# Own PSUM banks for the patch embeddings, an earlier order of the first loads, and the first group's closing chain at the end of the attention phase

### What does this kernel compute?

```python
tokens = patches @ W.T + b                       # (4, 196, 588) -> 128, then a class token and positions
h = concat([tokens + pos, txt], axis=1)          # (4, 709, 128)
x = layernorm(h)
# attention, 8 heads of 16, relative bias, then MLP with gelu
q, k, v = split(x @ w_qkv + b_qkv)
attn = softmax(q @ k.T * 0.25 + bias)
x1 = layernorm(x + (attn @ v) @ w_out + b_out, ln1_g, ln1_b)
h = h + layernorm(x1 + gelu(x1 @ w_mlp1 + b_mlp1) @ w_mlp2 + b_mlp2, ln2_g, ln2_b)
# mixture of 8 LSTM experts, 2 chosen per token; the time axis of the LSTM is the batch (4 steps)
n2 = layernorm(h)
top_vals, top_idx = top_k(n2 @ router_w + router_b, 2)
for each expert e:                                # input masked to the tokens that chose it
    gates = x_t @ Wi[e] + h_prev @ Wh[e] + b[e]
    c = sigmoid(f) * c + sigmoid(i) * tanh(g); hidden = sigmoid(o) * tanh(c)
    out[e] = hidden @ Wo[e] + bo[e]
h = h + sum of the two chosen experts, weighted by softmax(top_vals)
```

### What does the change do?

In front: each batch's embedding gets PSUM places that no other batch uses (batch 1 in bank 1, batch 2 in bank 6, batch 3 in bank 7), so that the wait for the read of an earlier batch falls away. The transposes of the normalised tokens alternate between banks 2-3 and 0-1. The fourth embedding stands behind the transposes of batch 0. Positions and their addend are loaded on ScalarE's queue behind the patches of batch 0, no longer on SyncE's queue ahead of text 0; text 2 is loaded before the projection weights, and the row vectors are loaded to 90 partitions and earlier. GpSimd spreads the queries of batch 0 ahead of the own rows of batch 2.

At the join: group 0's third residual moves from tile slot 26 to 24, its scaling to slot 23; its third norm, the transposes of it and their copy stand at the end of the front block. The last copy, sum, inversion and normalising of the attention stand in the second block, behind unit 0 on TensorE, and so do the route of group 0 and the whole chain of group 1, spread over later units than before.

```diff
@@ tokens_psum, turn banks @@
-            first = (0, 2 * BANK, 3 * BANK)[t] if b == 0 else (b % 2) * BANK + t * HID
+            first = (0, 2 * BANK, 3 * BANK)[t] if b == 0 else (None, 1, 6, 7)[b] * BANK + t * HID
+        def turn_banks(b):
+            return ps[:, 2 * BANK:4 * BANK] if b == 0 else ps[:, 0:2 * BANK]
@@ sync queue @@
-            sp.dma_start(pos, d["pos"]).then_inc(S["vectors_early"], 16)
-            sp.dma_start(add, d["add"]).then_inc(S["vectors_early"], 16)
             load_text(sp, 0)
             sp.dma_start(keep["ident"][:], d["ident"]).then_inc(S["ident_in"], 16)
             load_text(sp, 1)
+            load_text(sp, 2)
+            sp.dma_start(keep["rows"][0:NQ, :], every_partition(d["rows"], NQ, ROWS_N)).then_inc(S["rows_in"], 16)
             sp.dma_start(s["w_qkv"][:], d["w_qkv"]).then_inc(S["qkv_in"], 16)
...
-            load_text(sp, 2)
             load_text(sp, 3)
-            sp.dma_start(keep["rows"][:], every_partition(d["rows"], ROWS_N)).then_inc(S["rows_in"], 16)
@@ scalar queue @@
             act.dma_start(patches[0:LAST_ROWS, 0, PCH - 1, :], d["patches"][0][0:LAST_ROWS, PCH - 1, :]).then_inc(patches_in[0], 16)
+            act.dma_start(pos, d["pos"]).then_inc(S["vectors_early"], 16)
+            act.dma_start(add, d["add"]).then_inc(S["vectors_early"], 16)
             for b in range(1, B):
                 load_patches(act, b)
@@ scalar, front @@
             copy_tokens(0)
             apply(1)
+            apply(2)
+            copy_tokens(1)
             act.wait_ge(S["cols_in"], 16)
             keep_dense(0)
-            apply(2)
-            copy_tokens(1)
...
+            keep_turned(act, keep, C, closing_bank, 0)
@@ gpsimd, front @@
+            spread_queries(0)
             keep_own(2)
-            spread_queries(0)
             keep_own(3)
@@ vector, front @@
             text_stats(3)
+            apply(2)
             sum_tokens(3)
             dve.wait_ge(S["cols_in"], 16)
             low_dense(0)
-            apply(2)
             low_dense(1)
...
                 if n == 23:
                     second_residual(dve, c, C, closing_bank, 0)
-                if n == 26:
+                    scale_residual(dve, keep, c, C, 0)
+                if n == 24:
                     third_residual(dve, keep, c, C, 0)
-            dve.wait_ge(loads["closing"], 16 * 8)
-            normalise(dve, B * GROUPS - 1)
+            third_norm(dve, keep, c, C, 0)
@@ tensor, front @@
-                    if b >= 2:
-                        pe.wait_ge(S["tokens_read"], b - 1)
...
-            for b in range(B):
+            for b in range(3):
                 embed(b)
             turn_dense(0)
+            embed(3)
+            turn_dense(1)
             project_dense(0)
-            turn_dense(1)
             project_dense(1)
...
+            turn_tokens(pe, keep, C, closing_bank, 0, c["n2"], 2, C["n2_turned"])
@@ scalar, experts @@
-            keep_turned(act, keep, C, bank5, 0)
-            choice_weights(act, c, C, 0)
+            copy_out(act, keep, C, ps, LAST)
             for u in range(U):
-                if u == 1:
+                if u == 2:
+                    choice_weights(act, c, C, 0)
+                if u == 5:
                     scale_tokens(act, keep, c, C, bank7, 1)
...
-                if u == 2:
-                    keep_routes(act, keep, C, bank6, 0)
+                if u == 4:
+                    keep_routes(act, keep, C, bank5, 0)
+                if u == 6:
                     gelu(act, keep, c, C, bank7, 1, 0)
                     gelu(act, keep, c, C, bank4, 1, 1)
@@ vector, experts @@
-            third_norm(dve, keep, c, C, 0)
-            first_residual(dve, keep, c, C, bank7, 1)
-            choose_experts(dve, keep, c, C, bank6, 0)
-            first_norm(dve, c, C, 1)
-            lay_out_routes(dve, keep, c, C, 0)
+            invert(dve, keep, C, ps, LAST)
+            normalise(dve, keep, C, LAST)
             for u in range(U + 1):
                 if u >= 1:
                     hidden(u - 1)
+                if u == 1:
+                    choose_experts(dve, keep, c, C, bank5, 0)
+                if u == 2:
+                    first_residual(dve, keep, c, C, bank7, 1)
+                if u == 3:
+                    lay_out_routes(dve, keep, c, C, 0)
+                if u == 4:
+                    first_norm(dve, c, C, 1)
@@ tensor, experts @@
-            project(pe, keep, C, bank7, 1)
-            turn_tokens(pe, keep, C, bank5, 0, c["n2"], 2, C["n2_turned"])
-            route(pe, keep, C, bank6, 0)
+            pe.wait_ge(C["n2T_ready"], 1)
             for u in range(U + OUTPUT_LAG[-1]):
...
+                if u == 0:
+                    sums(pe, keep, C, ps, LAST)
+                    route(pe, keep, C, bank5, 0)
                 if u == 1:
+                    pe.wait_ge(C["att_ready"], GROUPS * B)
+                    project(pe, keep, C, bank7, 1)
+                if u == 3:
+                    turn_routes(pe, keep, c, C, bank5, 0)
+                if u == 4:
                     turn_tokens(pe, keep, C, bank7, 1, c["x1n"], 3, C["x_turned"])
-                if u == 2:
-                    turn_routes(pe, keep, c, C, bank6, 0)
+                if u == 5:
                     mlp_inner(pe, keep, c, C, bank7, 1, 0)
                     mlp_inner(pe, keep, c, C, bank4, 1, 1)
-                if u == 4:
+                if u == 7:
                     mlp_outer(pe, keep, c, C, bank7, 1)
```

More of the change, by code:

```diff
@@ L84, in starts, with every_partition @@
     return [round(c * (T - NQ) / (CORES - 1)) for c in range(CORES)]
-def every_partition(ap, n):
-    return bass.AP(tensor=ap.tensor, offset=0, ap=[[0, P], [1, n]])
+def every_partition(ap, rows, n):
+    return bass.AP(tensor=ap.tensor, offset=0, ap=[[0, rows], [1, n]])
 def allocate(nc, ctx, spec, prefix):
@@ L168, in side_by_side, with copy_out, sums, invert @@
     return bank[0:rows, 0:BG * n].rearrange("p (b c) -> p b c", b=BG)
+TURN, AV = 4 * BANK, 6 * BANK
+LAST = B * GROUPS - 1
+def copy_out(act, keep, C, ps, gi):
+    act.wait_ge(C["av_psum"], gi + 1)
+    if gi >= 2:
+        act.wait_ge(C["att_ready"], gi - 1)
+    act.activation(keep["oT"][:, gi % 2, :], ps[:, AV:AV + NQ], ACT.Copy).then_inc(C["oT_ready"], 1)
+def sums(pe, keep, C, ps, gi):
+    pe.wait_ge(C["oT_ready"], gi + 1)
+    pe.matmul(ps[:, AV + P:AV + P + NQ], keep["head_sum"][:], keep["oT"][:, gi % 2, :], start=True, stop=True).then_inc(C["sum_psum"], 1)
+def invert(dve, keep, C, ps, gi):
+    dve.wait_ge(C["sum_psum"], gi + 1)
+    if gi >= 1:
+        dve.wait_ge(C["o_scaled"], gi)
+    dve.reciprocal(keep["inv"][:], ps[:, AV + P:AV + P + NQ]).then_inc(C["inv_ready"], 1)
+def normalise(engine, keep, C, gi):
+    b, g = divmod(gi, GROUPS)
+    o = keep["oT"][:, gi % 2, :]
+    engine.wait_ge(C["inv_ready"], gi + 1)
+    engine.tensor_tensor(o, o, keep["inv"][:], ALU.mult).then_inc(C["o_scaled"], 1)
+    engine.wait_ge(C["o_scaled"], gi + 1)
+    engine.tensor_scalar(keep["att"][:, g, b, :], o, keep["b_v"][:, g:g + 1], None, ALU.add).then_inc(C["att_ready"], 1)
 def project(pe, keep, S, bank, gr):
@@ L299, in third_residual @@
     ins.then_inc(S["y_scaled"], 1)
+def third_residual(dve, keep, c, S, gr):
+    n = 3 * gr + 1
+    dve.wait_ge(S["rstd_ready"], n + 1)
     dve.wait_ge(S["y_scaled"], gr + 1)
@@ L431, in front_phase @@
         CUT = BANK // P
-        turn_banks, kq_banks, v_banks = (ps[:, n * BANK:(n + 2) * BANK] for n in (2, 4, 6))
-        TURN, AV = 4 * BANK, 6 * BANK
+        kq_banks, v_banks = (ps[:, n * BANK:(n + 2) * BANK] for n in (4, 6))
         closing_bank = ps[:, 7 * BANK:8 * BANK]
@@ L533, in _ @@
             stack_keys(1)
-            sp.dma_start(s["head_sum"][:], d["head_sum"]).then_inc(loads["closing"], 16)
+            sp.dma_start(keep["head_sum"][:], d["head_sum"]).then_inc(loads["closing"], 16)
             for name in ("b_v", "w_out", "w_mlp1", "w_mlp2", "router_w", "pick", "iota"):
@@ L638, in copy_turned @@
                 if n >= 2 * G_TILES and n % G_TILES == 0:
-                    act.wait_ge(S["av_psum"], n // G_TILES - 1)
+                    act.wait_ge(C["av_psum"], n // G_TILES - 1)
                 act.activation(probs_at(n, 0), turned_at(0), ACT.Copy).then_inc(S["turned_act"], 1)
[L642 to L649, removed]
+            for n in range(N + TURN_LAG + 1):
+                if n >= TURN_LAG + 1:
                     copy_turned(n - TURN_LAG - 1)
@@ L659, in _ @@
                     read_piece(n)
-                if n >= G_TILES + TURN_LAG + 1 and (n - TURN_LAG - 1) % G_TILES == 0:
-                    copy_out((n - TURN_LAG - 1) // G_TILES - 1)
+                if G_TILES + TURN_LAG + 1 <= n <= N + TURN_LAG and (n - TURN_LAG - 1) % G_TILES == 0:
+                    copy_out(act, keep, C, ps, (n - TURN_LAG - 1) // G_TILES - 1)
                 if n == 19:
@@ L735, in _ @@
             pool.wait_ge(loads["closing"], 16 * 8)
-            normalise(pool, 0)
```

(37 more changed lines are left out.)

54 lines of the change are left out of this document (22 added, 32 removed).

### What did one profiled run look like?

The page is one execution under the profiler, slowest core; times in us unless marked ns, Lnnn a source line. Parts: engine busy times, 40 slices in busy tenths (PEclk is TensorE's granted clock), DMA queues, the critical chain, the costliest instruction groups (busy, mean ns, idle before and its releaser), DMA issues. The chain is left out here.

```text
span 193.3 us, 4432 instructions; the slowest of 8 cores (191.0 to 193.3 us)
## 1 busy us (share of the span) xinstructions
PE 166.2 (86%) x1503; PEld 148.8 (77%) x1503; DVE 123.8 (64%) x443; ACT 115.4 (60%) x314; POOL 76.4 (40%) x164
## 2 busy tenths in 40 slices
PE   0993988677799899999895999779799999999993
PEld 0993976565777788978774899669598888999991
DVE  4006775294674778796666823786979799955343
ACT  0200318786685587659840699837488778756561
POOL 0022866762501084124132242673736355334231
PEclk9997599999999999999999559999999999999999
DMA  6999993477630369940000000000000000000000
GB/s 173 249 303 285 224 302 117 123 177 157 155 112 3 81 175 280 288 203 3 0 3 0 0 5 0 2 0 3 0 0 0 5 13 0 3 0 10 3 0 21
DMA packets 7272, 16.81 MB, mean 87 GB/s; under 512 B 1746, under 2 KB 3426, under 8 KB 6994
## 3 DMA queue, kind: packets, MB, share of 16 engines
q1 hardware_dynamic: 6290, 14.11, 26.1%
q10 hardware_dynamic: 960, 2.43, 4.3%
HBM read 13.44 MB, written 0.18 MB: 70 GB/s over the span
## 5 line engine op out<-in xcount | busy, mean ns | idle before, releaser
L1207 ACT ACTIVATE e_gate<-ps,k_b 128x181 f32<-128x181 f32 (+3 forms) x120 | 39.1, 379 | 15.9 <-PE ps L1406 14.4
L1406 PE MATMUL ps<-k_n2T,k_Wi 128*128 128x90 f32 (+1 forms) x240 | 43.9, 281 | 0.0
L1406 PEld LDWEIGHTS ps<-k_n2T,k_Wi 128*128 128x128 f32 x240 | 40.2, 205 | 0.2
L1405 PE MATMUL ps<-e_start,k_Wh 128*128 128x181 f32 (+1 forms) x128 | 33.1, 341 | 2.6 <-DVE e_start L1311 2.6
L900 PE MATMUL ps<-f_w_tok,f_shared 128*128 128x128 f32 (+5 forms) x120 | 19.2, 339 | 8.3 <-DMA f_shared<-in_patches 5.3
L900 PEld LDWEIGHTS ps<-f_w_tok,f_shared 128*128 128x128 f32 (+5 forms) x120 | 18.8, 216 | 8.5 <-DMA f_w_tok<-in_tok_W 5.2
L1266 POOL TENSOR_TENSOR e_ig<-e_gate 128x181 f32<-128x181 f32 (+2 forms) x24 | 11.4, 476 | 32.4 <-ACT e_gate L1207 32.4
L1405 PEld LDWEIGHTS ps<-e_start,k_Wh 128*128 128x128 f32 x128 | 19.3, 191 | 5.1 <-DVE e_start L1311 3.4
L656 ACT ACTIVATE f_logits<-f_logits,f_top 120x709 f32<-120x709 f32 x18 | 16.0, 890 | 11.5 <-DVE f_top L834 11.4
L1005 PE MATMUL ps<-f_kS,f_q_hi 128*120 128x512 f32 (+1 forms) x48 | 17.5, 366 | 1.3 <-DVE f_top L834 0.9
L834 DVE CUSTOM_DVE_ANT_0 f_logits<-ps,f_bias 120x709 f32<-120x709 f32 x18 | 15.9, 893 | 3.6 <-issue 3.6
(11 more groups left out here) (155 smaller groups left out, 357.6 us busy)
## 6 DMA issues: line engine op xcount, KB each, us to landing
k_Wi<-in_Wi SPq DMA_DIRECT2D x1, 2048.0 KB, 10.0
k_Wh<-in_Wh SPq DMA_DIRECT2D x1, 2048.0 KB, 16.9
f_bias<-in_bias SPq DMA_DIRECT2D x6, 332.3 KB, 15.5
f_shared<-in_patches ACTq DMA_DIRECT2D x3, 574.0 KB, 10.0
k_Wh<-in_text SPq DMA_DIRECT2D x4, 384.0 KB, 14.2
f_kS<-f_k_hi SPq DMA_DIRECT2D x8, 177.5 KB, 2.8
f_kS<-f_k_lo SPq DMA_DIRECT2D x8, 177.5 KB, 3.0
k_w_mlp<-in_w_mlp SPq DMA_DIRECT2D x2, 256.0 KB, 4.2
```

The source lines that it names most:

```text
L1207: act.activation(gate(u, g), gate_psum(u, g), ACT.Tanh if g == GG else ACT.Sigmoid, bias=keep["b"][:, UNITS[u][1], g:g + 1]).then_inc(S["g ...
L1405: pe.matmul(out, keep["Wh"][:, e, cols], begin(u, H), start=True, stop=False)
L1406: ins = pe.matmul(out[:, 0:x.shape[1]], keep["Wi"][:, e, cols], x, start=st == 0, stop=True)
```

### How long did it take before?

| | us |
|---|---|
| median of 3 runs | 195.74 |
| the profiled execution, its own time | 195.39 |
| span of its slowest core, on which the rows below are | 193.3 |
| TensorE busy | 166.2 (86%) |
| VectorE busy | 123.8 (64%) |
| ScalarE busy | 115.4 (60%) |
| GpSimd busy | 76.4 (40%) |
| first 49 matmuls of the embedding, from 7.73 us on | 6.79 |
| text of batch 0 landed, VectorE starts on it | at 15.97 |
| positions summed on GpSimd | from 13.23 to 14.22 |
| ScalarE busy between 105 and 120 us (2.70 + 4.08 + 4.79) | 11.57 |
| TensorE busy between 100 and 105 us | 2.69 |

### Faster or slower?

The kernel now needs 8.4% more time.

The kernel after takes 212.87 us (median of 4 runs, 211.92 to 213.89) for 195.65 us before (median of 4 runs): a ratio of 1.0837, 95% interval 1.0785 to 1.0889. It is slower by 17.2 us. In some executions one die runs slower at a lower granted clock; the ratios and their intervals leave such executions out, and where too few others remain, only the median and the spread of all are given. The profiled execution took 211.92 us, and its slowest core spans 210.1 us (the 8 cores 203.4 to 210.1 us).

The account below looks back on a forecast made before the run. Two stretches were taken to set the time: the front up to the first scores, and the join from attention to experts. Gains 4.3 + 4 + 1 - 1 = 8.3 us, so 195.7 - 8.3 = 187.4 us, between 183.5 and 191.5 us.

Parts of the forecast that it names:

- The front: Start to first scores: own banks remove TensorE's embedding wait, batch 0's turn goes earlier; scores near 34.3 us, 4.3 us gained.
- way to the other side: Patches 2 and 3 land later, so the front gives nothing; group 1's later chain delays the stages by the join's gain: 195 us.
- The row of 49 matmuls: Front embedding on TensorE: 60 matmuls for batches 2 and 3 took 9.92 us, although 49 matmuls before took 6.79 us.
- The join: Last attention values to unit 0 of the experts: only a transpose and a copy left, about 1.2 us; 4 us gained.
- The clock: TensorE's granted clock, 0.50 between 110 and 115 us, should stay up without the near-idle gap before it; 1 us gained.
- Group 1's chain may hold up the second stage: Expert units: group 1's chain, now inside them, may delay the second stage, which began at 121.90 us; 1 us taken off.

### Why was the prediction wrong?

The forecast was 187.4 us, faster with a chance of 0.86; the kernel took 212.87 us.

**Main cause.** TensorE now reaches the closing steps of the token path before VectorE, GpSimd and ScalarE have their inputs. Its matmuls run in the order of its list, so the expert units behind such a step wait with it, and behind several of these waits TensorE runs at the low clock for some microseconds. In the kernel before, VectorE laid out group 1's routes in unit 11 and TensorE turned them in unit 12, and waited 0.8 us for them. After the change both stand in unit 12. TensorE gets there right after issuing unit 12, VectorE only after the hidden state of unit 11, and the layout is a chain of small steps from 148.72 to 151.78 us: TensorE waits 3.36 us, no unit is issued, ScalarE waits 1.83 us for the next gates and GpSimd 5.84 us. With nothing but the second half of these steps moved late in the kernel before, it went from 195.75 to 203.95 us (ratio 1.0386, interval 1.0337 to 1.0435), nearly all of it between the first matmul of expert step 1 and that of step 2 (34.02 us for 26.92, mean of eight cores). That is half of the 17.2 us, shown by a run that moved nothing else: there TensorE waited 2.07 us for the last norm and 3.36 us for the routes, as in the changed kernel (1.90 and 3.36). The Trainium skill, in "TensorE: Matmul & The Clock Gate", section "Step-by-step: what each phase is for", says that only weight loads are pulled ahead and matmuls keep program order; the trace agrees, no matmul of unit 13 starts before that wait of 3.36 us ends.

**The other half, in the first eight units.** Unit 0 to step 1 grew by 10.2 us (14.05 to 24.29, mean of eight cores). On the slowest core TensorE waits there 3.27 us for the routes, 1.34 for a norm and 1.46 for the gelu; before, its longest wait in this stretch was one of 0.3 us for a state. A part is no loss but a move: matmuls worth 2.35 us that stood in the join before (2.66 us busy there, now 0.31). With all closing steps of the expert block put back to their old places in the kernel after, this stretch took 16.98 us (mean of eight cores) and the kernel 203.42 us, 9.5 us less. So the places are the cause of most of it here too; 2.9 us of the stretch's growth stayed. The number of ScalarE's table loads did not change: three of 1.28 us each among the first units, before and after. How much each single wait costs in this half was not isolated: laying out the routes earlier on VectorE alone gave 6.0 us for both halves together.

**The front: "I expect the first scores near 34.3 us, 4.3 us gained".** This step failed. The turn of batch 0 did start 3.92 us earlier (23.40 for 27.32 us), but the scores started at 39.38 us for 38.59. The prediction took what lies between the turn and the scores as serial work of ScalarE and GpSimd that shifts as a whole. Three things took the lead. First, TensorE's own list: the four embeddings ended at 27.63 us, for 27.49 before, and batch 0's projection stands behind the fourth of them, as before, and now behind the second turn too, so it began at 28.50 us for 29.26. The own banks took the wait of 3.04 us for the read of batch 0 away, but one of 2.62 us for the patches of batch 1 came in its place: the patches of the later batches landed 13.6 us behind their issue for 10.0 (medians). The prediction's way to the other side had named a late landing of the patches. Second, ScalarE's list: the norm of batch 2 and the second batch's copy stand ahead of batch 0's keys, so the high part came at 31.79 us for 31.23 and, as VectorE waited for ScalarE, the low part at 33.67 for 33.14; TensorE waited 2.22 us for it. Third, the clock: TensorE needed 4.62 us at 0.63 from there to the scores, for 3.65 us at 1.00 before. The row of 49 matmuls from 7.73 us on does not show the embedding's start, which is at 5.25 us; the two later batches took 9.92 us with a granted clock of 0.67 from 17.57 to 27.32 us. With the front part alone the kernel took 198.12 us for 196.91 (ratio 1.0082, interval 1.0047 to 1.0116), and the mean start of the scores was 37.57 us, for 37.84 before. More than half of what its mean span grew by (0.8 of 1.3 us) lay further on, between step 1 and step 2, where four cores took 28.6 us at a clock of 0.94 for 26.9 us at 1.00; why was not found.

**The join: "4 us gained".** Right in itself. From the end of the values to unit 0 it is 0.98 us for 5.05 (mean of eight cores). But it was expected to arrive at the end, and it did not: the matmuls taken out of the join, and the waits for their inputs, came back among the units.

**The clock: "without that gap it should stay up", 1 us gained.** Wrong in sign. The gap ahead of unit 0 went, but the new waits are gaps too, and on the slowest core the clock was low (0.50) already from 108 to 110 us, ahead of the first long wait. On the slowest core the granted clock between unit 0 and step 1 was 0.61, for 0.71 before, and 0.85 between step 1 and step 2, for 1.00: more time at the 1.2 GHz level. From the end of the values to step 2 TensorE's busy time grew from 40.32 to 48.71 us and its idle time from 5.95 to 13.22 us, so on this core the lower clock carries about half of the loss there. In the run that moved only the second half of the steps, the same product of the state took 0.88 us behind each wait and 0.50 us between them, and of the 8.46 us that its stretch grew on the slowest core 6.23 us were busy time. The low clock came with the new places: the matmuls and their operands are the same, and it fell mostly behind the new waits. Where matmuls that nobody reads were put into the two waits for the routes, the kernel took 210.54 us for 212.87, and with the same list the stretch from step 1 to step 2 took 29.9 us on the four cores whose clock stayed at 1.00 and 34.3 us on the others, at 0.83: 4.4 us for the clock alone. The Trainium skill describes such a pattern in "TensorE: Matmul & The Clock Gate", section "HAM oscillation — how this bites in real kernels": waits between bursts bring the slow clock back each time. This trace agrees in part: the clock is 0.50 from 115 to 130 us and from 155 to 160 us, behind the waits of 3.27 and 3.36 us, but behind the one of 1.90 us on the same core it stayed at 1.00 (135 to 150 us).

**"Group 1's chain may hold up the second stage, I take off 1 us."** This is the term that was mis-sized: it is 17.1 us (10.2 in the first eight units and 6.9 in the next eight, means of eight cores), not 1. In it are the low clock of these stretches and the 2.35 us of matmuls that moved in from the join. The direction was named, in this term and in the way to the other side, where it was allowed to eat only what the join gains, for 195 us. The thing to compare was, for each step, how many units its place in TensorE's list stands behind the place of its producer in VectorE's list.

### What carries over to other kernels?

When steps are moved between loops on several in-order engines, write down for each handed-over value the producer's and the consumer's place, in units of the loop, and how far the consumer's engine runs ahead; a step that loses its unit of slack costs the wait, delays everything queued behind it, and here often cost TensorE's clock for a while after. Here moving one small chain by one or two units cost 8.2 us, and a join shortened by 4.1 us was paid back four times over. And a wait taken away in front buys nothing until each engine's list up to the next join has been read: of 3.92 us of lead at the turn, 3.16 were gone at the projection, which stood behind a fourth embedding that ended no earlier, and the rest went at two new items ahead of the keys in ScalarE's list.

### What was not expected of the hardware?

The low clock does not follow a wait alike on every core. In the changed kernel TensorE waited 1.90 us for the last norm on core 1, and the pairs of the state's product behind it took 0.51 us; on core 2 it waited 1.91 us at the same place, and they took 0.88 us. For the stretch from unit 0 to step 1 two cores with the same list needed 22.43 us at a granted clock of 0.85 and 26.46 us at 0.61.

The low level can cost more than the waits. In the run that moved only the second half, the matmuls behind a wait of 2.07 us on the slowest core took 0.88 us where the same ones took 0.50 us a little later, and on that stretch TensorE's busy time grew by 6.23 us, the two waits together being 5.43 us. The slowest of the eight suffers more than the mean: the mean span grew by 14.7 us (192.16 to 206.82), the kernel by 17.2 us.
